# Stage boundaries of a two-layer mixture and attention kernel: banks, parities, mean squares and fillers moved, loops written out

**Profiler page.** How to read it: one execution, slowest core, us unless ns; L and a number is a source line. 1 busy time by engine, 2 the same in 40 slices (tenths; PEclk the granted TensorE clock), 3 DMA queues, 4 the chain that set the end, 5 groups by cost and what they waited for, 6 DMA issues and landing times. The chain is left out here.

```text
span 580.9 us, 12912 instructions
## 1 busy us (share of the span) xinstructions
PE 512.1 (88%) x4494; PEld 353.8 (61%) x4494; DVE 425.1 (73%) x1004; ACT 359.6 (62%) x677; POOL 163.3 (28%) x206
## 2 busy tenths in 40 slices
PE   8988868879999999999998679999999754899797
PEld 3555634457878888788886547777777542333332
DVE  4897877756676675766666279888898468599977
ACT  0255984536664646546453157888888781999594
POOL 2000000080100000000000157777776246456500
PEclk9799777969999999999999869999999979899989
DMA  7760000002322322223220000000000000000025
GB/s 194 245 262 2 1 1 0 1 1 92 93 91 75 100 81 91 84 81 91 79 65 0 2 1 4 3 3 3 4 2 4 3 0 0 2 1 0 0 82 209
DMA packets 16547, 29.83 MB, mean 51 GB/s; under 512 B 4696, under 2 KB 4984, under 8 KB 16240
## 3 DMA queue, kind: packets, MB, share of 16 engines
q1 hardware_dynamic: 13312, 25.56, 13.7%
q10 hardware_dynamic: 3056, 3.56, 2.0%
q0 software_dynamic: 128, 0.03, 0.0%
HBM read 24.84 MB, written 4.31 MB: 50 GB/s over the span
## 5 line engine op out<-in xcount | busy, mean ns | idle before, releaser
L906 ACT ACTIVATE moe_high<-moe_act_h 128x512 fp32r<-128x512 f32 x64 | 40.4, 632 | 66.1 <-DVE moe_act_h L980 59.9
L1252 POOL TENSOR_TENSOR att_probs<-att_probs,att_inv 128x512 f32<-128x512 f32 x64 | 67.6, 1087 | 34.0 <-DVE att_inv L1215 34.0
L963 DVE TENSOR_TENSOR moe_low<-moe_act_h,moe_high 128x512 fp32r<-128x512 f32 x64 | 46.6, 729 | 31.5 <-ACT moe_high L906 30.9
L1033 POOL COPY mask_pad<-gate_high 128x32 f32 (+1 forms) x16 | 6.8, 452 | 221.7 <-POOLq L601 113.3
L832 PE MATMUL moe_bank<-moe_high,w_high 128*128 128x512 f32 x128 | 51.7, 404 | 2.8 <-DVE moe_low L963 2.8
L980 DVE TENSOR_TENSOR moe_act_h<-moe_act_h,big 128x512 f32<-128x512 f32 x56 | 38.6, 689 | 17.9 <-ACT moe_act_h L917 17.9
L917 ACT ACTIVATE moe_act_h<-moe_bank,b 128x512 f32<-128x512 f32 x64 | 43.5, 680 | 12.9 <-PE moe_bank L803 12.8
L832 PE MATMUL moe_bank<-moe_high,w_low 128*128 128x512 f32 x128 | 51.3, 401 | 0.0
L832 PE MATMUL moe_bank<-moe_low,w_high 128*128 128x512 f32 x128 | 50.8, 397 | 0.0
L1284 ACT ACTIVATE att_probs_t<-att_bank 128x512 f32<-128x512 f32 x64 | 37.6, 612 | 21.1 <-PE att_bank L1143 21.1
L1552 PE MATMUL ffi_bank<-ffi_xq,gu_t 128*128 128x512 bf16 (+1 forms) x192 | 46.2, 387 | 3.6 <-DVE big L1577 3.3
(11 more groups left out here) (249 smaller groups left out, 1249.4 us busy)
## 6 DMA issues: line engine op xcount, KB each, us to landing
big<-gate_dram SPq DMA_DIRECT2D x56, 256.0 KB, 3.1
x_all<-in_x SPq DMA_DIRECT2D x8, 512.0 KB, 7.6
out<-ffo_y SPq DMA_DIRECT2D x8, 512.0 KB, 2.6
big<-in_w ACTq DMA_DIRECT2D x1, 1024.0 KB, 8.3
big<-in_w SPq DMA_DIRECT2D x1, 1024.0 KB, 9.9
big<-in_down ACTq DMA_DIRECT2D x1, 704.0 KB, 7.0
big<-in_gate ACTq DMA_DIRECT2D x1, 640.0 KB, 5.0
big<-in_up ACTq DMA_DIRECT2D x1, 640.0 KB, 6.0
```

What stands on the lines that cost most here:

```text
L906: nc.scalar.activation(high[:, n % 2, :], act_h[:, n % 2, :], ACT.Copy).then_inc(high_ready, 1)
L963: nc.vector.tensor_tensor(low[:, n % 2, :], act_h[:, n % 2, :], high[:, n % 2, :].bitcast(F32), ALU.subtract).then_inc(low_ready, 1)
L1252: nc.gpsimd.tensor_tensor(part, part, bcast_last(inv[:, g, :], SEQ), ALU.mult).then_inc(norm_ready, 1)
```

**Timings so far.**

| | before |
|---|---|
| median of 3 runs | 581.56 us (578.76 to 583.01) |
| the profiled execution's own time | 582.71 us |
| its span | 580.9 us, mean granted TensorE clock 0.941 |
| TensorE busy | 512.1 us, 88% |
| VectorE busy | 425.1 us, 73% |
| ScalarE busy | 359.6 us, 62% |
| GpSimd busy | 163.3 us, 28% |
| instructions | 12912 |

**Reference program.**

```python
def _L0_ffn_ref(x, router_w, router_b, W1, b1, W2, b2):
    ...
    h1 = jnp.einsum('btd,nde->btne', x, W1) + b1
    h1 = jax.nn.gelu(h1, approximate=False)
    out_per_expert = jnp.einsum('btne,nef->btnf', h1, W2) + b2
    output = jnp.sum(out_per_expert * routing_mask[..., None], axis=-2)
    return output

def _L1_cond_ref(x, mask, conditioning, Wq, Wk, Wv, Wo, rms_scale, Wc, bc):
    H = 16
    D = E // H
    scale = D ** (-0.5)
    q, k, v = (proj(Wq), proj(Wk), proj(Wv))
    scores = jnp.einsum('bhsd,bhtd->bhst', q, k) * scale
    scores = jnp.where(mask[None, None, :, :], -jnp.inf, scores)
    attn = jax.nn.softmax(scores, axis=-1)
    out = jnp.einsum('bhst,bhtd->bhsd', attn, v)
    out = out.transpose(0, 2, 1, 3).reshape(B, S, E)
    out = out @ Wo.T
    rms = jnp.sqrt(jnp.mean(out * out, axis=-1, keepdims=True) + EPS)
    xn = out / rms * rms_scale
    mod = jax.nn.silu(conditioning) @ Wc.T + bc
    shift, sc = jnp.split(mod, 2, axis=-1)
    xn = xn * (1.0 + sc[:, None, :]) + shift[:, None, :]
    return xn

def _L1_ffn_ref(x, clip_x, clip_down, w_gate, w_up, w_down):
    def _act_fake_quant(x, clip_factor):
        scale = jax.nn.sigmoid(clip_factor) * jnp.max(jnp.abs(x)) / QMAX
        return jnp.clip(_ste_round(x / scale), -QMAX - 1.0, QMAX) * scale
    ...
    xq = _act_fake_quant(x, clip_x[0])
    gate = jnp.einsum('bsh,ih->bsi', xq, _weight_fake_quant(w_gate))
    up = jnp.einsum('bsh,ih->bsi', xq, _weight_fake_quant(w_up))
    h = _act_fake_quant(jax.nn.silu(gate) * up, clip_down[0])
    return jnp.einsum('bsi,hi->bsh', h, _weight_fake_quant(w_down))

x = x + _L0_ffn_ref(_L0_cond_ref(x, ...), ...)
x = x + _L1_ffn_ref(_L1_cond_ref(x, ...), ...)
```

**Change tried.**

- In the expert stage the last chunk's queries and keys get a bank each (four), the two halves of the values go to the banks of the first layer; ScalarE copies the four, VectorE the two.
- The parities of the heads are made by VectorE at the start of the expert stage; of the first quad's keys one form is made by ScalarE, the other by GpSimd.
- The scales of 24 of the 32 pairs are made in attention, in its step 17 of 0 to 18, by VectorE and ScalarE ahead of the copies of the last two quads; the norm stage makes the other 8, and its scaling waits for them only at the seventh chunk.
- ScalarE runs a one-element function at the end of the expert stage (Exp), in attention's step 15 (Sqrt) and at the end of the norm stage (Silu).
- TensorE gets fillers (products that nobody reads): 4 times 3 at the start of the expert stage, 4 at attention's.
- In the norm stage one of the two products that spread the maximum comes before the wait for it, in another bank. The first rounding of ffn_in is divided between ScalarE and VectorE.
- The register loops of route, experts, normalise, ffn_in and ffn_out are written out.

```diff
...
@@ -749,12 +749,14 @@
         BANK_STEPS = (1, 2, 3, 4, 6, 7)
         BANK_OF = (0, 1, 0, 1, 1, 0)
         V_BANKS = (2, 3)
+        LAST_BANKS = (qkv_bank[0], qkv_bank[1], gate_bank[0], gate_bank[1])
+        LAST_V_BANKS = h1_bank
 
         def chunks(engine, body):
 
             body(0, True, True)
             body(1, False, True)
-            with engine.Fori(2, CHUNKS - 1) as c:
+            for c in range(2, CHUNKS - 1):
                 body(c, False, True)
             body(CHUNKS - 1, False, False)
 
@@ -879,13 +881,47 @@
 
                 hidden(0, 0)
                 hidden(0, 1)
+                occupy(nc, w, out_bank[0], 3)
                 mask_turn(0)
+                occupy(nc, w, out_bank[0], 3)
                 gate(0, 0)
                 gate(0, 1)
+                occupy(nc, w, out_bank[0], 3)
                 first_layer(0, 2)
+                occupy(nc, w, out_bank[0], 3)
+                def last_qk():
+
+                    c, passes = CHUNKS - 1, ((0, x2_high), (0, x2_low), (1, x2_high))
+                    for k in range(KT):
+                        pe.wait_ge(x2_low_ready, c * KT + k + 1)
+                        for i in range(4):
+                            if k == 0 and i < 2:
+                                pe.wait_ge(qk_copied, c * 4 - (i == 1))
+                            weight = w["wq"] if i < 2 else w["wk"]
+                            for part, x2 in passes:
+                                last = nc.tensor.matmul(LAST_BANKS[i][:, :], weight[:, part, k, (i % 2) * P:(i % 2 + 1) * P],
+                                                        x2[:, k, :], start=k == 0 and x2 is x2_high and part == 0,
+                                                        stop=k == KT - 1 and part == 1)
+                            if k == KT - 1:
+                                last.then_inc(qkv_ready, 1)
+
+                def last_v():
+
+                    c, passes = CHUNKS - 1, ((0, x2_high), (0, x2_low), (1, x2_high))
+                    for i in range(2):
+                        for t in range(2):
+                            at = (2 * i + t) * P
+                            for k in range(KT):
+                                for part, x2 in passes:
+                                    last = nc.tensor.matmul(LAST_V_BANKS[i][:, t * D:(t + 1) * D], x2[:, k, at:at + P],
+                                                            w["wv"][:, part, k, :], start=k == 0 and x2 is x2_high and part == 0,
+                                                            stop=k == KT - 1 and part == 1)
+                        last.then_inc(qkv_ready, 1)
+
                 chunks(pe, body)
-                for i in range(6):
-                    qkv(CHUNKS - 1, i)
+                last_qk()
+                pe.wait_ge(act_ready, CHUNKS * NE)
+                last_v()
 
             @block.scalar
             def _(act):
@@ -951,9 +987,17 @@
                 for n in range(1, AHEAD):
                     high_before(0, n)
                     gelu(0, n)
+                def last_copy(i):
+
+                    c = CHUNKS - 1
+                    act.wait_ge(qkv_ready, c * 6 + i + 1)
+                    dst = (q_all if i < 2 else k_all)[:, c * TILES:(c + 1) * TILES, i % 2, :]
+                    nc.scalar.activation(dst, LAST_BANKS[i][:, :].rearrange("p (t n) -> p t n", n=P), ACT.Copy).then_inc(qk_copied, 1)
+
                 chunks(act, body)
-                for i in (0, 1, 4, 5):
-                    copy(CHUNKS - 1, i)
+                for i in range(4):
+                    last_copy(i)
+                nc.scalar.activation(w["loaded"][:, :], w["clips"][:, 0:1], ACT.Exp)
 
             @block.vector
             def _(v):
@@ -1018,9 +1062,21 @@
                 for n in range(AHEAD):
                     low_before(0, n)
                     weigh(0, n)
+                def last_copy(i):
+
+                    c = CHUNKS - 1
+                    v.wait_ge(qkv_ready, c * 6 + 4 + i + 1)
+                    src = LAST_V_BANKS[i][:, :].rearrange("p (t h j d) -> p t h j d", t=2, j=2, d=DH)
+                    for b in range(2):
+                        for j in range(2):
+                            dst = v_all[j * SEQ:(j + 1) * SEQ, c * TILES + 2 * i:c * TILES + 2 * i + 2, b, :, :]
+                            last = nc.vector.tensor_copy(dst, src[b * SEQ:(b + 1) * SEQ, :, :, j, :])
+                    last.then_inc(v_copied, 1)
+
+                nc.vector.tensor_reduce(w["par"][:, :], w["heads"][:, :].rearrange("p (i j) -> p j i", j=2), AX_X, ALU.add)
                 chunks(v, body)
-                for i in V_BANKS:
-                    copy(CHUNKS - 1, i)
+                for i in range(2):
+                    last_copy(i)
 
             @block.gpsimd
             def _(pool):
...
@@ -1076,12 +1132,12 @@
         probs_t = s.sb("probs_t", [P, GROUPS, CH])
         heads_t = s.sb("heads_t", [P, CH])
         squares = s.sb("squares", [P, D])
-        names = ("par_ready", "v_cleared", "k_ready", "v_ready_v", "v_ready_a", "score_ready", "max_ready", "shift_ready",
+        names = ("half_ready", "v_cleared", "k_ready", "v_ready_v", "v_ready_a", "score_ready", "max_ready", "shift_ready",
                  "exp_ready", "sum_ready", "inv_ready", "norm_ready", "turned", "turned_copied", "val_ready",
-                 "heads_copied", "out_ready", "kept", "squared")
-        (par_ready, v_cleared, k_ready, v_ready_v, v_ready_a, score_ready, max_ready, shift_ready,
+                 "heads_copied", "out_ready", "kept", "squared", "rms", "rms_ready", "root_ready")
+        (half_ready, v_cleared, k_ready, v_ready_v, v_ready_a, score_ready, max_ready, shift_ready,
          exp_ready, sum_ready, inv_ready, norm_ready, turned, turned_copied, val_ready,
-         heads_copied, out_ready, kept, squared) = (s.sem(n) for n in names)
+         heads_copied, out_ready, kept, squared, rms, rms_ready, root_ready) = (s.sem(n) for n in names)
         big = w["big"]
         q_all = big[:, 0:KT * TOK].rearrange("p (t k n) -> p t k n", t=PAIRS, k=KT)
         out_all = big[:, 0:KT * TOK].rearrange("p (u n) -> p u n", u=QUADS)
@@ -1113,6 +1169,8 @@
             def _(pe):
                 def scores(u):
                     pe.wait_ge(k_ready, u + 1)
+                    if u == 0:
+                        pe.wait_ge(half_ready, 1)
                     need(pe, exp_ready, unit(u - 1, GROUPS - 1))
                     for x in range(2 * KT):
                         for g in range(GROUPS):
@@ -1189,6 +1247,7 @@
                     if live(u - 1):
                         values(u - 1)
 
+                occupy(nc, w, bank[7], 4)
                 every_quad(step)
 
             @blocks.vector
@@ -1218,7 +1277,11 @@
                     v.wait_ge(out_ready, u + 1)
                     nc.vector.tensor_copy(out_all[:, u, :], proj_bank[:, :]).then_inc(kept, 1)
 
+                me = Order(v, rms)
+
                 def step(u):
+                    if u == QUADS + 1:
+                        rms_scales(nc, w, v, me, 0, squared, rms_ready, root_ready)
                     if live(u - 3):
                         keep(u - 3)
                     if live(u):
@@ -1232,8 +1295,6 @@
                     if live(u):
                         values(u)
 
-                nc.vector.tensor_reduce(par[:, :], w["heads"][:, :].rearrange("p (i j) -> p j i", j=2), AX_X,
-                                        ALU.add).then_inc(par_ready, 1)
                 v.wait_ge(v_cleared, 1)
                 every_quad(step)
 
@@ -1241,7 +1302,7 @@
             def _(pool):
                 def keys(u):
                     need(pool, score_ready, unit(u - 2, 1))
-                    for j in range(2):
+                    for j in range(1 if u == 0 else 0, 2):
                         last = nc.gpsimd.tensor_scalar(k_eo[:, u % 2, :, :, :, j, :].rearrange("p t k b n -> p (t k b) n"),
                                                        k_all[:, u, :, :], par[:, j:j + 1], 1.0, ALU.mult, ALU.mult)
                     last.then_inc(k_ready, 1)
@@ -1261,7 +1322,6 @@
                         normalise(u, 0)
                         normalise(u, 1)
 
-                pool.wait_ge(par_ready, 1)
                 keys(0)
                 nc.gpsimd.memset(v_bd[:, :, :, :, :, :, :], 0.0).then_inc(v_cleared, 1)
                 every_quad(step)
@@ -1313,13 +1373,51 @@
                     if live(u):
                         exponent(u, 2)
                         exponent(u, 3)
+                    if u == QUADS + 1:
+                        rms_roots(nc, w, act, 0, rms_ready, root_ready)
                     if live(u - 3):
                         square(u - 3)
                     if live(u):
                         values(u)
-
+                    if u == QUADS - 1:
+                        nc.scalar.activation(w["loaded"][:, :], w["clips"][:, 0:1], ACT.Sqrt)
+
```

(91 more changed lines are left out.)

**Effect.** Change in run time: -0.99%.

| | before | after |
|---|---|---|
| median | 582.60 us (20 runs, 578.76 to 586.27) | 576.61 us (20 runs, 572.98 to 581.70) |
| ratio to before | | 0.9901, 95% interval 0.9876 to 0.9926 |
| span of the profiled execution | 580.9 us | 576.9 us |
| mean granted TensorE clock in it | 0.941 | 0.954 |
| instructions | 12912 | 12083 |

By the ratio the change gives 5.8 us of 582.6. Executions of one program lie up to 9 us apart here, and their granted clocks differ (0.944 to 0.970 after), so two single traces are compared stretch by stretch, never by their ends. The first stage (prepare) is an example: its code is the same in both, and route's first product began at 91.91 us in the trace of before and at 89.79 in the trace after, 2.1 us apart.

The account below looks back on a forecast made before the run. Stage middles were taken as held by their engines' own work, so gains lie at the boundaries: 4.3 - 0.5 + 1.7 = 5.5 us, plus 0.5 for clock and fillers; 575.5 us expected, in 570 to 580.

Parts of the forecast that it names:

- Six banks, early parities, Exp load: End of the expert stage: banks 2.4 us, parities and halved first keys 0.6, Exp load of 1.28 gone; together 4.3 us.
- The clock behind that boundary: Attention's second 7 us, at 0.68 before: with fewer gaps ahead, the clock may recover sooner, 0 to 2 us.
- The scale chain in attention: End of attention: 2.8 us saved between the stages, last projection 2.7 to 3.6 us later; net loss 0.5 us.
- Before ffn_in: Before the feed-forward stage: one product fewer after the maximum, 0.5 us gained.
- ffn_in's start: Start of the feed-forward stage: Silu load of 1.28 us away and first rounding halved, 1.2 us gained.
- The written-out loops: Middle of each stage: held by its engines' own work, which writing out the loops leaves as it is; no gain counted.
- The way to slower that I named: Whole kernel: fillers and scale chain cost more, clock falls earlier, engines wait for instructions; 585 us, chance 0.06.
- The fillers at the experts' start: Start of the expert stage: up to 0.7 us lost on the path, as much may be won.

**Why the prediction was right, and where its terms were off.**

Forecast were 575.5 us in 570 to 580, faster by 6.1 us on the 581.56 first measured. Measured were 576.61 us against 582.60, a ratio of 0.9901 (0.9876 to 0.9926), 5.8 us; that is 0.99%, on the line between "faster by over 1%" (given 0.5) and "within 1%" (given 0.44). The largest term was right, but two others were wrong, two were not shown and one was missing. That the sum came so near is in part luck.

**The main cause is the boundary from the expert stage to attention, and in it the added banks.** With this boundary alone the kernel took 576.30 us, ratio 0.9902 (0.9863 to 0.9941), as much as the full change. With the same boundary but the last chunk's queries, keys and values still through two banks in the old order it took 579.24 us, ratio 0.9962 (0.9922 to 1.0002). So the six banks (four for queries and keys, two for values) are worth 3.5 us by the timing, with an interval of about 0.2 to 6.8. The traces show where. From the last rounding rest of x (the point from which the last chunk's queries can start) to attention's first exponent the old boundary took 20.39 and 22.78 us in two traces, the new one with two banks 19.60 us, and the one with six banks 15.6 to 15.7 us in each of five. With two banks TensorE stands 2.15 us for VectorE's copies of the values, the Exp load has no products of the values behind which to run, and the clock fell somewhere in this stretch in all three traces; with six it fell in none.

**Six banks, early parities, Exp load: forecast 4.3 us off.** The step held. From that rounding rest to the first exponent it was 20.39 us before and 15.69 with this boundary alone, 4.7 us. The single terms in the traces before and after were 2.36 (forecast 2.4) to the last copy, 0.70 (0.6) to the first scores and 1.68 (1.3) to the first exponent. Of the first, 1.3 us are the clock, which fell in the last keys of before: with two banks and those keys at the full clock it took 12.50 us to the last copy, not 13.80, so the chain itself is worth 1.0. The load is 1.28 us in the rows and was ahead of the first exponent; it now runs while the values' products go on. The Trainium skill, "ScalarE: Activation LUTs", What ACT_TABLE_LOAD costs, puts a load at 1283 ns and adds about 1.4 us of draining to each switch. The trace agrees with the first number. A drain is not seen behind the load, as the first exponent before started at 337.67, right at the end of the load that began at 336.38; nor ahead of it, as the early Sqrt load of the changed kernel began at 445.46, when ScalarE's copy ahead of it had ended at 445.44.

**The clock behind that boundary: forecast up to 2 us sooner, 0.5 us counted with the fillers.** Not shown. With the boundary alone, attention's start ran at full clock (1.00 in 332 to 338 us) and took 17.41 us from the first exponent to the first kept quad, where it was 18.86 before. But in the profiled execution of the full change the same code had the clock down to 0.60 for 7 us and took 19.50. Of five traces with six banks three took 17.4 us and two 19.5; of three with two banks the times were 17.42, 18.32 and 18.86. The two groups overlap, so no gain behind the first exponent can be credited to the change. The Trainium skill, "TensorE: Matmul & The Clock Gate", Part 1, calls the number of slow products in one kernel run-variable; the traces here agree, with 17.4 and 19.5 us for one piece of code.

**The scale chain in attention: forecast a loss of 0.5 us.** This term failed. The stretch from VectorE's copy of quad 13 (of 0 to 15) to the norm stage's first scaling took 13.52 us before and 13.51 with the chain put back; in the changed kernel it took 17.11 us, and 15.87 in another trace of the same code there: 2.4 to 3.6 us lost. The gain at the opening of the norm stage was right (3.55 to 0.64 us, 2.9). The cost was not: I had the last projection 2.7 to 3.6 us later, and counted from the copy of quad 13 it began 5.1 us later (6.16 to 11.30) and was copied 6.5 later (8.20 to 14.69). I had counted VectorE's chain and its wait for ScalarE's last heads. I had put at nothing what the early Sqrt load does to TensorE, which stood 2.15 us behind it where it had stood 0.78, and the clock: both projections then took 3.4 us instead of 1.9 to 2.0. With the same gap the first of them ran at full speed in the 15.87 us trace, so the fall belongs to the execution. With VectorE's copy put ahead of the chain, the stretch took 13.40 us and the kernel 573.87 us, ratio 0.9843 (0.9785 to 0.9901). The order in VectorE's queue is thus worth 2.5 to 3.7 us in the traces, though the intervals of these two kernels' ratios overlap; the early Sqrt load was not tried by itself.

**Before ffn_in: forecast 0.5 us from one product less.** Right, from the norm stage's maximum to the scales 2.83 to 2.26 us.

**ffn_in's start: forecast 1.2 us off from the Silu load and the halved rounding.** This term failed. The first Silu came 0.7 us sooner after the scales (4.02 to 3.30 us), but from the scales to ffn_in's maximum it was 56.23 us before, 56.74 after, and 56.23 with the scale chain put back, where the early load stays. The kernel with only the loops written out keeps the late load and the undivided rounding, and its stretch took 55.99 us. So the early load and the halved rounding gained nothing and, by single traces, lost 0.2 to 0.8. The profile shows what set the pace: ScalarE, now early, waited 1.01 and 1.02 us for TensorE's next products (1.01 and 0.81 with the scale chain put back), while TensorE's granted clock in the first 7 us of the stage was 0.60 and 0.72; it was 0.75 in the kernel with only the loops written out. Before, the 1.28 us of the load seem to have been hidden behind products that TensorE had to make anyway; this is argued from the rows, not tested, and no run has the early load alone.

**The written-out loops: forecast nothing, as the work in the middle of a stage stays the same.** A small gain was missed. With them alone the kernel took 579.65 us, ratio 0.9959 (0.9930 to 0.9988). In the traces a chunk of the expert stage took 24.72 to 24.79 us on average with the loops (three traces) and 24.54 to 24.61 without (five), some 1 us over all stages; the 2.4 us of the timing is more than these. The way to slower that I named, engines waiting for longer straight code, did not come, as the interval lies below 1. The Trainium skill, "Runtime: NRT & Kernel Launch", Instruction fetch mechanics, says that a taken branch can break the sequential prefetch and make the engine wait. The five shorter chunks agree in direction; no run here separates the fetch from the branch and register instructions.

**The fillers at the experts' start: forecast up to 0.7 us lost, as much won.** Without them the changed kernel took 575.19 us, ratio 0.9908, against 0.9901: no difference that the times resolve. In single traces the first chunk took 23.7 us with them (mean clock 1.00 from 116 to 130 us in three traces) and 24.0 to 26.6 without (0.51 to 0.88 in five).

As a sum of stretches: 4.7 at the boundary, 0.6 lost to 1.5 won by the clock behind it, 0.9 to 1.3 by the loops, 0.6 at the norm stage's end, 0.3 to 2.9 at the experts' start, less 2.4 to 3.6 at attention's end and up to 0.8 in ffn_in, gives 1.5 to 8.6 us; 5.8 were measured. That range is too wide to test the terms by their sum.

**What to carry to other kernels.**

Look at the last pass through a pair of buffers that was tuned for overlap: when nothing else runs any more, idle PSUM banks of finished work turn a chain of product, copy, product into one run of products, and what follows (here a table load) finds work to hide behind. Before work is moved into an earlier stage, read the queue of the engine that takes it, and put it behind whatever frees a buffer that another engine waits for. A table load taken off an engine's path is worth its 1.28 us only if that engine is what the others wait for at that moment: here it paid ahead of the first exponent, and not ahead of the first Silu or, with two banks, at the end of a stage that waited for ScalarE. And put ahead of work that TensorE waited for, it widened a gap of 0.78 us to 2.15.

**What was not expected of the hardware.**

The granted clock of one piece of code differs from one execution to the next, and this spread is as large as the effects under study: attention's start, from its first exponent to the first kept quad, took 17.4 us in some traces and 18.3 to 19.5 in others, the first expert chunk without fillers 24.0, 25.4, 25.5 and 26.6 us. Away from such falls, the same stretch repeats within a few hundredths to tenths of a us (97.84 to 98.24 us for 13 quads of attention), so a trace read by stretches resolves what whole times, 9 us apart, do not.
